# Grouping the value matmuls of an attention stage by three tiles and moving row-maximum matmuls

### What does this kernel compute?

```python
xn = _layernorm(x)                                   # x: 1 x 2048 x 1024, float32
qkv = xn @ attn_qkvw + attn_qkvb                     # 32 heads, 32 columns each
scores = jnp.einsum('bhqd,bhkd->bhqk', q, k) * scale # 2048 x 2048 a head
probs = jax.nn.softmax(scores, axis=-1)
ctx = jnp.einsum('bhqk,bhkd->bhqd', probs, v)
attn = ctx @ attn_ow + attn_ob
# feed-forward: 64 experts of rank 8, the top 16 of a router as gates
z = jnp.einsum('bsd,nd->bsn', xn, A_w)
ffn = jnp.einsum('bsn,on->bso', z_gated, B_w) * SCALING
out = x + attn + ffn
```

### Which lines change?

The values are taken in groups of 3, 3, 2, 3, 3 and 2 tiles, after steps 3, 6, 8, 11, 14 and the next head's 0. In the last head they stay in pairs. Steps 3 and 11 make three row-maximum matmuls, 7 and 15 five, so that the runs between two groups of values hold 11, 12, 9, 11, 12 and 9 of them. The fifth stands ahead of the step's other matmuls. Head 0's lists of maxima stay. With the shift, the last row maximum of the next head falls in step 12; the reduction of all its maxima follows that step's four. Queries of a later head are loaded once three tiles' values of this head are done.

```diff
+VALUES_AT = {0: (14, 15), 3: (0, 1, 2), 6: (3, 4, 5), 8: (6, 7), 11: (8, 9, 10), 14: (11, 12, 13)}
+LAST_VALUES_AT = {0: (14, 15), **{t: (t - 2, t - 1) for t in range(2, TT, 2)}}
+MAXIMA_AT = {3: 3, 7: 5, 11: 3, 15: 5}
...
-            hn, tn = (h + 1, t + LEAD) if t + LEAD < TT else (h + 2, t + LEAD - TT)
-            return [(hn, tn, b) for b in range(QB)] if hn < HEADS else []
+            first = QB * (TT * h + LEAD) + sum(MAXIMA_AT.get(i, QB) for i in range(t))
+            every = [(1 + n // (QB * TT), n // QB % TT, n % QB) for n in range(first, first + MAXIMA_AT.get(t, QB))]
+            return [u for u in every if u[0] < HEADS]
...
-                        sp.wait_ge(pv_done, TT * h + 4)
+                        sp.wait_ge(pv_done, TT * h + 3)
...
+                lead, ahead = (ahead[:-QB], ahead[-QB:]) if h >= 1 else ([], ahead)
+                for u in lead:
+                    scores(*u)
...
-                if t == 0 and h >= 1:
-                    values(h - 1, TT - 2)
-                    values(h - 1, TT - 1)
-                if t % 2 == 0 and t >= 2:
-                    values(h, t - 2)
-                    values(h, t - 1)
+                taken = (LAST_VALUES_AT if h == LAST else VALUES_AT).get(t, ())
+                if t == 0:
+                    if h >= 1:
+                        for tp in taken:
+                            values(h - 1, tp)
+                else:
+                    for tp in taken:
+                        values(h, tp)
                     if h == LAST:
-                        last_sums(t - 2)
-                        last_sums(t - 1)
+                        for tp in taken:
+                            last_sums(tp)
```

### What does the profiler show before the change?

How to read it: one execution, slowest core, us unless ns; L and a number is a source line. 1 busy time by engine, 2 the same in 40 slices (tenths; PEclk the granted TensorE clock), 3 DMA queues, 4 the chain that set the end, 5 groups by cost and what they waited for, 6 DMA issues and landing times. The chain is left out here.

```text
span 2536.7 us, 34182 instructions
## 1 busy us (share of the span) xinstructions
PE 2485.9 (98%) x12856; PEld 1621.9 (64%) x12856; DVE 1502.6 (59%) x2524; ACT 1224.8 (48%) x2311; POOL 1631.6 (64%) x556
## 2 busy tenths in 40 slices
PE   6999999999989999999999999999999999989999
PEld 4788888888745555555555555555555555548887
DVE  7511110104578788888788878878878888521232
ACT  5211111110056666666676666666767666761000
POOL 0111101221069999999999999999999999962111
PEclk9999999999989999999999999999999999999999
DMA  4233335223277877777877877777787787564332
GB/s 166 92 124 124 124 124 165 92 77 115 75 179 153 164 147 164 165 151 158 167 151 156 167 150 161 165 157 153 164 167 146 163 165 154 114 159 142 113 105 88
DMA packets 174704, 359.26 MB, mean 142 GB/s; under 512 B 90401, under 2 KB 115489, under 8 KB 143521
## 3 DMA queue, kind: packets, MB, share of 16 engines
q0 software_dynamic: 22752, 165.69, 33.0%
q1 hardware_dynamic: 151808, 191.70, 26.7%
HBM read 127.42 MB, written 63.70 MB: 75 GB/s over the span
## 5 line engine op out<-in xcount | busy, mean ns | idle before, releaser
L1143 DVE TENSOR_REDUCE part_max<-ps_b 128x1 f32<-128x512 f32 x1984 | 1214.3, 681 | 273.3 <-PE ps_b L1016 273.2
L967 POOL TENSOR_TENSOR psum_p<-psum_p,probs 128x2048 f32<-128x2048 f32 x253 | 1182.1, 4672 | 50.6 <-ACT probs L1129 40.2
L1129 ACT ACTIVATE probs<-ps_b 128x512 f32<-128x512 f32 x1920 | 971.2, 623 | 357.5 <-PE ps_b L1006 354.2
L1006 PE MATMUL ps_b<-qp,kp 97*128 97x512 f32 x1344 | 548.7, 413 | 0.0
L1016 PE MATMUL ps_b<-kp,qp 96*128 96x512 f32 x1344 | 535.9, 400 | 7.2 <-DMA qp<-qk_scr 6.6
L1034 PE MATMUL ps_b<-probs,vh 128*32 128x512 f32 x3840 | 464.5, 598 | 0.5 <-ACT probs L1129 0.5
L1006 PEld LDWEIGHTS ps_b<-qp,kp 97*128 97x128 f32 x1344 | 252.4, 188 | 222.4 <-issue 135.8
L329 POOL TENSOR_TENSOR wlo<-wraw,whi 128x1024 fp32r<-128x1024 f32 x20 | 48.0, 2402 | 401.2 <-ACT whi L489 401.2
L1006 PE MATMUL ps_b<-qk 97*128 97x512 f32 x704 | 290.7, 416 | 5.3 <-PEq L82 5.2
L1016 PEld LDWEIGHTS ps_b<-kp,qp 96*128 96x128 f32 x1344 | 256.7, 191 | 56.5 <-DVE part_max L1143 17.8
L1016 PE MATMUL ps_b<-qk 96*128 96x512 f32 x640 | 254.2, 397 | 0.0
(11 more groups left out here) (120 smaller groups left out, 2422.3 us busy)
## 6 DMA issues: line engine op xcount, KB each, us to landing
psum_q<-probs POOLq DMA_DIRECT2D x158, 1024.0 KB, 7.7
qk<-qk_scr SPq DMA_DIRECT2D x66, 256.0 KB, 7.2
qk_scr<-ehi SPq DMA_DIRECT2D x16, 1024.0 KB, 3.9
qk_scr<-elo SPq DMA_DIRECT2D x16, 1024.0 KB, 6.7
kp<-qk_scr SPq DMA_DIRECT2D x63, 256.0 KB, 4.1
qp<-qk_scr SPq DMA_DIRECT2D x63, 256.0 KB, 8.0
wraw<-wcat SPq DMA_DIRECT2D x21, 512.5 KB, 7.5
craw<-cz_scr SPq DMA_DIRECT2D x14, 768.0 KB, 5.0
```

Source lines behind the costliest of these rows:

```text
L967: pool.tensor_tensor(acc[:, :], first[:, :], tile(h, t)[:, :], ALU.add).then_inc(pool_done, 1)
L1006: pe.matmul(ps[:, st_bank(n), :], kp[s][0:PACK + 1, t * P:(t + 1) * P], qp[s][0:PACK + 1, b * NQ:(b + 1) * NQ], start=True, stop=True).the ...
L1129: act.activation(tile(h, t)[:, b * NQ:(b + 1) * NQ], ps[:, st_bank(n), :], ACT.Exp, scale=SCALE).then_inc(exp_done, 1)
L1143: dve.tensor_reduce(part_max[hn % 2][:, tn, b:b + 1], ps[:, ring_bank(u), :], AX_X, ALU.max) \
```

### How long did it take before?

| | before |
|---|---|
| time, median of 3 | 2531.05 us (2530.52 to 2538.25) |
| profiled execution | 2538.51 us, span 2536.7 us |
| TensorE busy | 2485.9 us (98%) |
| GpSimd busy | 1631.6 us (64%) |
| VectorE busy | 1502.6 us (59%) |
| ScalarE busy | 1224.8 us (48%) |

### What was expected?

TensorE's own list was taken to bound each head, about 48 us. Waits of 1.45 us less 0.56 us saved on switches gave 0.9 us a head, some 27 us; 20 was taken, so 2551 us, range 2522 to 2568.

### Did it help?

Change in run time: +1.3%.

The changed kernel took 2568.2 us (median of 4 runs, 2565.32 to 2572.95) against 2532.89 us for the kernel before in the same comparison: ratio 1.0128, 95% interval 1.0108 to 1.0149, some 35 us slower. The profiled execution took 2565.32 us. The two profiled executions are only 27 us apart, because what follows the attention, which the diff leaves alone, took 281 us in that of the kernel before and 274 us in that of the changed kernel: only in the first did TensorE stand still for 3.9 us near 2284, waiting for ScalarE. The attention itself grew by 35 us, from 1564 to 1599 us.

A forecast was written before the change was run, and what follows sets the result against it.

The forecast's parts named there:

- TensorE sets the length of a head: Attention stage: TensorE never stands still, so a head lasts as long as its own list, about 48 us.
- Two switches fewer save 0.56 us a head: Switches between scores and values: six groups in place of eight save 2 x 0.28 us a head.
- the 17 worked out for the switches: Saved switches between scores and values, summed over 31 heads: about 17 us.
- VectorE's slack ends near the tenth bank of a run: Score runs: VectorE falls behind 0.14 us a bank; runs of 8 never use up the slack, 11 and 12 do.
- 0.1 us for steps 1 to 3, 0.25 for 4 to 6 and 0.75 for 12 to 14: Estimated TensorE waits for VectorE in long score runs; the last also holds maxima reduction and transposed row.
- 0.1 us lost after the transpose: Steps 12 to 14 of the kernel before: about 0.1 us a head taken as already lost.
- Steps 9 to 11 cost 0.45 us: Score run also holding the reciprocal (0.25 us, which waited for its transfer): waits of 0.45 us a head.
- 27 us worked out, 20 taken: Whole kernel: 0.9 us a head net loss gives some 27 us; 20 taken, as the 0.1 us rests on one place.
- one term, 0.1 us from the end of a reduction to the matmul that had waited for its bank: Row-maximum matmul that had to wait: begins 0.1 us after VectorE is done, read at one place after the transpose.
- The strongest other side: VectorE returns banks sooner, waits vanish, only switches count: about 2515 us; chance of faster by over 0.3%: 0.20.

### Why was the prediction right in direction and short in size?

The prediction was 2551 us, 20 us above the 2531 us of the kernel before, with a range of 2522 to 2568 us. The measured time is 2568.2 us, 35 us above the 2532.9 us of the kernel before in the same comparison: slower, as forecast, but just past the upper end of the range, so that the size was clearly too small.

The main cause: runs of 11 and 12 row-maximum matmuls between value groups outrun VectorE, which needs 0.61 us for a bank that TensorE fills each 0.47 us, with four banks between them. The lost time is 1.65 us in a typical head against 0.23 before. With every maximum reduced over half a bank, in both kernels, it fell to 0.16 us, and the changed kernel went from 2568.2 to 2534.5 us while the kernel before went only from 2532.9 to 2523.5. The 11 us that then still lay between them were a second limit, which the changed kernel with full maxima does not show: sums matmuls waited for transfers that GpSimd issued too late. With one of its additions a head left out as well, in both kernels, groups of three took 2510.1 us and pairs 2521.5.

**TensorE sets the length of a head: right.** It was busy in all of the 1200 us looked at before, so each wait put between its matmuls lengthened the head. The Trainium skill, in Perfetto Trace Analysis under Optimization Strategy, says that the same gap repeating on the engine that should be saturated can mean that there are too few buffers. This trace agrees: 205 waits of the weight loads for VectorE in 1200 us, four banks.

**Two switches fewer save 0.56 us a head: right, slightly low.** They saved 0.64 us. With halved maxima and one GpSimd addition a head fewer, groups of three beat pairs by 11.5 us, with some 6 us more still lost in steps 9 to 11: 17.5 us, near the 17 worked out for the switches. The Trainium skill states in TensorEngine Tiling (Array Packing), Key Properties, that changing the tiling mode drains TensorE. Here the scores are 97 x 128 and 96 x 128, the values 128 x 32, and the scores at the two ends of a value group take 0.32 and 0.34 us where a score otherwise takes 0.235. This trace agrees in that both ends cost extra time; that the extra is the drain, no run here shows.

**VectorE's slack ends near the tenth bank of a run: right.** In nearly every head the first row-maximum matmul that came late (over 0.51 us after the one before it) was the 11th in steps 1 to 3 and 4 to 6, mostly the 9th or 10th in steps 9 to 11, and the 9th in steps 12 to 14. The waits had been put at 0.1 us for steps 1 to 3, 0.25 for 4 to 6 and 0.75 for 12 to 14, and came to 0.18, 0.30 and 0.87. The kernel before had been put at 0.1 us lost after the transpose; it lost 0.23, so by luck two errors of the same size cancel there (0.65 us net against 0.64 measured). The wait in steps 12 to 14 was the greatest, as forecast, since the reduction of the maxima and the transposed row fall into the same run.

**Steps 9 to 11 cost 0.45 us: this term was mis-sized.** The typical head lost 0.29 us there, the average of 29 heads 0.52, and a further 0.09 in the values behind, so 0.61 in all. In three heads the reciprocal waited 1.40 to 1.44 us for the transfer of the sums, the row-maximum matmuls behind it filled the banks, and TensorE stood still for 1.26 to 1.27 us; after two of these pauses the granted clock was 0.50 for some 3.3 us. These heads took 50.7 to 52.5 us in place of 49.16. The prediction had the reciprocal and its wait as a fixed fraction, and not as a rare event that a lower granted clock can make larger. The kernel before had such waits of VectorE too, 13 in 1200 us with one of 1.2 us, and the steps 9 and 10 of that head took their usual 3.94 us: only four maxima followed, and four banks were free.

**27 us worked out, 20 taken: the second fault of size.** The loss was 35 us. The average head grew by 1.99 - 0.23 - 0.64 = 1.12 us (1.99 is 1.65 for the typical head, 0.23 for the average over the median in steps 9 to 11, 0.09 for the values behind, 0.02 for the rest), which is 33 us in 29 heads; head 0, on which the prediction put nothing, grew by another 2 us. The sum of 27 us was nearer than the 20 taken in its place. The reason given for the cut was that one term, 0.1 us from the end of a reduction to the matmul that had waited for its bank, rested on one place. The weight load of such a matmul began 0.05 us after the reduction's end (median of 399), and yet the waits in the long runs came to 1.99 us in the average head and not to the 1.55 worked out, so that term gave no reason to expect less than the sum.

**The strongest other side, waits in the shadow of queued matmuls and 2515 us, did not happen.** A row-maximum matmul that had run out of banks started 0.60 us after the one before it.

**What the diff added besides groups.** The values in groups of three with four maxima in each step took 2573.8 us; the shifted maxima with values in pairs took 2545.5 us; both together 2568.2. Moving a maximum out of a long run saved 0.36 us there and cost 0.235 us where it landed, and the reduction of all maxima, which moved into steps 12 to 14 with it, cost 0.13 us. In pairs the move saved only 0.06 us, so the shift alone lost 12.5 us.

### What carries over to other kernels?

Before merging bursts of one kind of matmul to save switches, count the longest run that this leaves of the other kind: slack falls with each bank by the consumer's time less the producer's, and the run at which it is used up is worked out from one timeline row of each engine. Long runs also remove the free buffers that hid a late transfer on the consumer, so look at the longest wait in the trace and not only at the average. When two engines drain one interleaved stream, thinning out the part of one speeds up the stream for the other, which may then be the limit.

### What did the runs show that was not expected?

- Taking a matmul out of a run whose scores alternate between two consumers saved 0.06 us and not 0.235: with seven row maxima instead of eight the run went at ScalarE's pace, 0.50 us a bank with three banks, and the shifted maxima alone cost 12.5 us.
- With maxima at half cost, groups of three shortened the typical head to 47.67 us, and the kernel still took 2534.5 us against 2523.5 us for pairs: sums matmuls waited up to 3.74 us for transfers that GpSimd issues late. With one of its nine additions a head left out as well, this was gone and the groups won by 11.5 us. So GpSimd's list binds with groups of three at 47.67 us a head, and did not with pairs at 48.16 us. No run tells whether the shorter head or the grouping itself makes the difference.
- Three pauses of TensorE were equally long, 1.26 to 1.27 us. After two of them the granted clock was 0.50 for some 3.3 us, and these heads were 3.3 us longer than their neighbours; after the third it stayed at 1.00, and that head was 1.5 us longer. The Trainium skill describes in TensorE: Matmul & The Clock Gate, The HAM clock gate, a gate that halves this engine's clock by its recent activity. This trace agrees: the granted clock was 1.00 or 0.50, and in heads 1 to 30 it fell only after such a pause.
